# ScalarE's table load for exponentials, moved behind its copy of the turned q

## The chip, the cores and the metric

The kernel runs on one core of one Trainium2 chip. The metric is the device time of one execution in microseconds (us). Below, PE is TensorE (with PEld for its weight loads), DVE is VectorE, ACT is ScalarE, POOL is GpSimd and SP is SyncE, which issues the transfers.

## The reference

One attention layer with a post-norm on x of shape (8, 1024, 256), then two further layers, again with a post-norm. The change touches the two further layers only. With 8 heads of 64, a window of 128 keys and HID = 682, each of them computes:

```python
h = shift_token(x)
q, k, v = jnp.split(h @ wqkv, 3, axis=-1)            # 8 heads of 64
q, k = rotary_xpos(l2norm(q) * qs, l2norm(k) * ksc)
o = local_attention(q, k, v)                         # softmax over the own and the previous window
x = x + o @ wo
h = layernorm(shift_token(x)) * lg + lb
a, g = jnp.split(h @ w1 + b1, 2, axis=-1)
x = x + (a * jax.nn.gelu(g, approximate=False)) @ w2 + b2
```

So ScalarE needs exponentials for every tile (softmax) and a gelu for every tile (the gate g), and the two functions stand in different tables of that engine.

## The kernel before

The attention pass (the first 1.8 ms) is not touched. The pass of the two layers handles 128 tiles of 128 rows (64 for each layer) in a software pipeline: `plan_layers` writes out one list of steps, and every engine runs its own part of that list in that order, with semaphores between the engines. One turn s of the planning loop holds steps of several tiles: the projections of tile s, the turning of tile s-1, the softmax of tile s-2, the output of tile s-3, and the feed-forward part of a group of four tiles (`MGRP`), which is spread over four turns. A group's `mlp_in` has six parts of hidden units: parts 0 and 1 stand in the first of these turns, 2 and 3 in the second, 4 and 5 in the third; the fourth has the `mlp_out` steps. So three turns of four hold a pair of gelus.

Around the second gelu of a pair, the order is this:

- PE: `mlp_in` of the odd part (L911 to L913: six matmuls for the gate half g, then six for the half a; part 5 is a tail of 42 units and has one half with both in it, six matmuls), `turn_q` (L1054, four transposes), `project_k` (L911 to L913, six matmuls), `turn_k` (L1054, four transposes), `project_q` (six matmuls), `p_transpose` of part 2 (L1075, four transposes of softmax weights).
- ACT: gelu (L1224), the load of the exponentials' table, `turn_q`'s copy (L1182), four heads' worth of softmax in `exp` part 3 (L1197, two exponentials), `turn_k`'s copy (L1182), `p_transpose`'s copy (L1190).

All three transposing steps write one PSUM bank, `turn_bank`. Before each of them PE waits on `turn_taken` for the copy of the one before: `turn_k` waits for ACT's copy of q, `p_transpose` of part 2 for ACT's copy of k.

The table is loaded by a one-element activation into `table_warm`, ahead of which the compiler puts an ACT_TABLE_LOAD: one for Gelu ahead of each even part (L1219), one for Exp behind each odd part (L1228). The copies run under either table.

Of the kernel before, what the change touches and what calls it, by code (L numbers as in the profile page):

```python
# [10 lines left out]
ACT = mybir.ActivationFunctionType  # L11
# [630 lines left out]
ALL = 2 * TILES  # L642
# [153 lines left out]
def layers_pass(nc, both, x1_src, x2_scratch, out):  # L796


    with ExitStack() as ctx:
        def sb(name, shape, dt=F32):  # L800
            return ctx.enter_context(nc.sbuf_tensor(f"l_{name}", shape, dt))
# [3 lines left out]
        def sem(name):  # L805
            s = ctx.enter_context(nc.semaphore(f"l_{name}"))
            sems.append(s)
            return s
# [12 lines left out]
        exponent, zero_col, zero_row = both.exponent, both.zero_col, both.zero_row  # L821
# [7 lines left out]
        table_warm = sb("table_warm", [P, 1])  # L829
# [67 lines left out]
        warmed = sem("warmed")  # L897
# [8 lines left out]
        def tile_of(dram, n):  # L906
            return dram[n // T, n % T * P:(n % T + 1) * P, :]
# [7 lines left out]
        def tiles():  # L915
# [33 lines left out]
            def after(eng, semaphore, kind, n, part=0, per=1):  # L949

                if (kind, n, part) in made:
                    eng.wait_ge(semaphore, per * made[kind, n, part])

            def after_use(eng, semaphore, kind, n, part=0):

                if (kind, n, part) in used:
                    eng.wait_ge(semaphore, used[kind, n, part])

            def windows(t):

                return (0, 1) if t else (1,)
# [9 lines left out]
            with nc.Block() as block:  # L971
                @block.sync
                def _(sp):
                    for s in steps:
                        n = s.n
                        if s.kind == "load":
                            after_use(sp, out_taken, "wo", n - XS)
                            if n >= TILES:
                                sp.wait_ge(stored[n % MGRP], stores[n - TILES])
                            sp.dma_start(x[:, n % XS, :], tile_of(x2_scratch if n >= TILES else x1_src, n % TILES))\  # L980
                              .then_inc(x_loaded[n % XS], 16)
                            after(sp, by_cos_done, "rope_cos", n - 4)
                            after(sp, by_sin_done, "rope_sin", n - 4, per=2)
                            sp.dma_start(rope[:, n % 4].rearrange("p k w d -> p (k w d)"),
                                         both.rope_scratch[n // TILES, n % T * P:(n % T + 1) * P]).then_inc(rope_loaded[n % 4], 16)
                        if s.kind == "w_load":
                            if n >= STAGES:
                                sp.wait_ge(stage_hi, hi_count[n - STAGES])
                                sp.wait_ge(stage_lo, lo_count[n - STAGES])
                            for to, src in staged(n)[0]:  # L990
                                sp.dma_start(to, src).then_inc(stage_loaded[n % STAGES], 16)
                        if s.kind == "y_shift":

                            after_use(sp, out_taken, "wo", n)
                            after_use(sp, small_filled, "ln_transpose", n - 2)
                            to = normed[:, n % 2, P:D]
                            first = y[P - 1:P, (n - 1) % T, P:D] if n % T else zero_row[:]
                            sp.dma_start(to[0:1], first).then_inc(y_shifted[n % 2], 16)
                            sp.dma_start(to[1:P], y[0:P - 1, n % T, P:D]).then_inc(y_shifted[n % 2], 16)
                        if s.kind == "load_x1":  # L1000
                            if n - MGRP >= TILES:
                                sp.wait_ge(f_summed, made["mlp_out", n - MGRP, 0] - TILES)
                            sp.dma_start(x1_in[:, n % MGRP], tile_of(x1_src, n - TILES)).then_inc(x1_loaded[n % MGRP], 16)
                        if s.kind == "finish":
                            if n >= TILES:
                                sp.wait_ge(x_out_ready, s.count - TILES)
                            else:
                                after(sp, mlp_summed, "mlp_out", n)
                            sp.dma_start(tile_of(out if n >= TILES else x2_scratch, n % TILES), x_out[:, n % MGRP]).then_inc(stored[n % MGRP], 16)

                    for kind, done, per in (("finish", stored, 16), ("load_x1", x1_loaded, 16), ("load", x_loaded, 16),
                                            ("load", rope_loaded, 16), ("y_shift", y_shifted, 32)):
                        for k, semaphore in enumerate(done):
                            uses = sum(s.kind == kind and s.n % len(done) == k for s in steps)
                            if uses:
                                sp.wait_ge(semaphore, per * uses)
                    sp.wait_ge(stage_lo, lo_count[-1])
# [121 lines left out]

                @block.scalar  # L1140
                def _(act):
                    for s in steps:
                        n, t = s.n, s.n % T
                        if s.kind == "w_split":
# [34 lines left out]
                        if s.kind in ("turn_q", "turn_k"):  # L1179
                            act.wait_ge(turn_filled, s.use + 1)  # L1180
                            out = q_t[:] if s.kind == "turn_q" else k_t[:, :, n % 2, :]
                            act.copy(out, turn_bank.rearrange("p (k q) -> p k q", k=OC)).then_inc(turn_taken, 1)  # L1182
                        if s.kind == "p_transpose":
                            act.wait_ge(turn_filled, s.use + 1)

                            after(act, attend_done, "attend", n - 1, s.part // 2)
                            src = turn_bank.rearrange("p (h w q) -> p h w q", h=2, w=2)
                            out = probs_t[:, s.part].rearrange("p (h w) q -> p h w q", h=2)
                            keys = len(windows(t))
                            act.copy(out[:, :, 0:keys, :], src[:, :, 0:keys, :]).then_inc(turn_taken, 1)  # L1190
# [24 lines left out]
                        if s.kind == "mlp_in":  # L1215
                            if s.part % 2 == 0:
                                if s.count > 1:
                                    act.wait_ge(warmed, s.count - 1)
                                act.activation(table_warm[:], zero_col[:], ACT.Gelu).then_inc(warmed, 1)  # L1219
                            act.wait_ge(pair_filled, s.pair + 1)  # L1220
                            if s.count > 1:
                                act.wait_ge(hid_product, s.count - 1)
                            rows, of = (slice(0, P),) * 2 if s.part < FULL else (TAIL_ROWS, slice(0, TAIL))
                            act.activation(gate[rows, :], pair_banks[s.pair % 2][of, :], ACT.Gelu,  # L1224
                                           bias=b1_g[of, n // TILES, s.part:s.part + 1]).then_inc(gated, 1)
                            if s.part % 2:
                                act.wait_ge(warmed, s.count - 1)
                                act.activation(table_warm[:], zero_col[:], ACT.Exp).then_inc(warmed, 1)  # L1228

# [299 lines left out]
```

## Time and profile before

| what | before |
|---|---|
| three runs | 4415.21, 4417.81, 4424.78 us; median 4417.81 |
| the profiled execution | 4413.32 us, its span 4411.5 us |
| PE busy | 4181.2 us (95%) |
| DVE busy | 3524.4 us (80%) |
| ACT busy | 3090.3 us (70%) |
| POOL busy | 2225.9 us (50%) |
| mean granted clock of TensorE | 0.983 |

Busy shares are means over the whole span. The two layers take the stretch from about 1813 us to the end. Times in rows count from the span's start. A matmul's duration reaches past the start of the next one, since matmuls are pipelined: what PE loses is read from the starts.

### The profile page before, as it was taken

The numbers are of one execution on the slowest core, as the hardware profiler recorded it, in microseconds if no ns is written. First come the engines' busy times: TensorE is split into PE (matmuls) and PEld (weight loads), VectorE is DVE, ScalarE is ACT, GpSimd is POOL, SyncE is SP. The second block draws the span as 40 slices with busy tenths as digits, with TensorE's granted clock in tenths as the row PEclk, the third lists the DMA queues.
The fourth block names the chain that finished last, engine by engine and source line by source line (L and its number), as shares of the span: only waits on it lengthen the run. The fifth ranks groups of instructions, "written<-read, shape, count | busy, mean of one in ns | idle before, by whom it ended". The sixth has DMA issues, their size and how long they took to land.

```text
span 4411.5 us, 90095 instructions
## 1 busy us (share of the span) xinstructions
PE 4181.2 (95%) x28544; PEld 2565.2 (58%) x28544; DVE 3524.4 (80%) x8110; ACT 3090.3 (70%) x7003; POOL 2225.9 (50%) x3208
## 2 busy tenths in 40 slices
PE   5999999999999999699999999999999999999997
PEld 2223232323233322478787788877777878778886
DVE  4898989898988896477777777777788888888886
ACT  1687777777777787376767767676677676776764
POOL 6545454545555440355555555554455555555552
PEclk7999999999999999799999999999999999999998
DMA  3000000000000000100000000001111010110100
GB/s 83 11 11 21 11 21 11 22 10 23 9 24 17 7 16 11 54 29 25 25 22 28 24 25 25 21 29 35 33 37 32 28 33 28 35 32 28 33 23 27
DMA packets 133395, 112.52 MB, mean 26 GB/s; under 512 B 22440, under 2 KB 130896, under 8 KB 132944
## 3 DMA queue, kind: packets, MB, share of 16 engines
q1 hardware_dynamic: 128576, 106.23, 8.0%
q8 instruction: 251, 4.11, 0.4%
q10 hardware_dynamic: 4368, 0.54, 0.1%
q14 instruction: 200, 1.64, 0.1%
HBM read 70.55 MB, written 27.26 MB: 22 GB/s over the span
## 4 chain that ended last, share of the span: by engine, by line
PE 53%; ACT 3%; DVE 2%; POOL 1%; issue 1%; DMA 0%; SPq 0%; POOLq 0%; ACTq 0%; DVEq 0%
PE l_psum L911 11%; PE l_psum L913 10%; PE l_psum L912 10%; PE l_psum L1066 6%; PE l_psum L1092 5%; PE l_psum L1075 5%; PE l_psum L1054 2%; PE l_psum L1081 2%; PE l_psum L1107 1%; ACT L1228 1%; PE l_psum L1033 1%; ACT l_gate L1224 1%; DVE l_probs L1279 0%; POOL l_work_a L1391 0%; PE l_psum L1137 0%
## 5 line engine op out<-in xcount | busy, mean ns | idle before, releaser
L477 DVE TENSOR_REDUCE a_row_max<-a_psum 128x1 f32<-128x512 f32 x2048 | 1305.1, 682 | 95.4 <-PE a_psum L363 81.8
L431 ACT ACTIVATE a_probs<-a_psum 128x512 f32<-128x512 f32 x2048 | 1130.8, 605 | 351.0 <-PE a_psum L379 346.7
L363 PE MATMUL a_psum<-a_stacks 48*128 48x512 f16 x2048 | 682.7, 387 | 8.6 <-DVE a_row_max L477 7.1
L379 PE MATMUL a_psum<-a_stacks 50*128 50x512 f16 x2048 | 650.5, 382 | 17.5 <-ACT a_probs L431 15.2
L386 PE MATMUL a_psum<-a_probs,a_v_ones 128*17 128x512 f32 x4096 | 539.0, 598 | 0.0
L379 PEld LDWEIGHTS a_psum<-a_stacks 50*128 50x128 f16 x2048 | 151.5, 93 | 644.1 <-issue 543.1
L1197 ACT ACTIVATE l_probs<-l_probs,l_neg_max 128x256 f32<-128x256 f32 (+1 forms) x1024 | 496.5, 489 | 11.2 <-DVE l_neg_max L1279 11.2
L1391 POOL TENSOR_TENSOR l_work_a<-l_work_a,l_work_b 128x512 f32<-128x512 f32 x256 | 395.1, 1543 | 185.0 <-DVE l_work_a L1269 183.2
L1190 ACT COPY l_probs_t<-l_psum 128x512 f32<-128x512 f32 (+1 forms) x512 | 284.7, 556 | 277.0 <-PE l_psum L1075 272.8
L1279 DVE CUSTOM_DVE_ANT_0 l_probs<-l_psum,b_mask 128x256 f32<-128x256 f32 (+1 forms) x1024 | 355.2, 404 | 130.9 <-PE l_psum L1066 129.5
L1383 POOL TENSOR_TENSOR l_inv_norm<-l_clipped,b_exponent 128x16 f32<-128x16 f32 x128 | 375.8, 2936 | 10.7
L911 PE MATMUL l_psum<-b_wqkv,l_h_t 128*128 128x512 f32 x768 | 338.9, 441 | 8.6 <-issue 7.0
L1380 POOL TENSOR_SCALAR l_clipped<-l_squares_sum 128x16 f32<-128x16 f32 x128 | 33.5, 262 | 596.9 <-DVE l_squares_sum L1253 596.9
L1075 PE MATMUL l_psum<-b_ident,l_probs 128*128 128x128 f32 x1920 | 306.3, 279 | 11.3 <-ACT l_probs_t L1190 5.2
L1394 POOL TENSOR_TENSOR l_rot<-l_work_a,l_inv_norm 128x512 f32<-128x512 f32 x256 | 301.9, 1179 | 20.1
L913 PE MATMUL l_psum<-b_wqkv,l_h_t 128*128 128x512 f32 x768 | 306.2, 399 | 0.0
L912 PE MATMUL l_psum<-b_wqkv,l_h_t 128*128 128x512 f32 x768 | 305.8, 398 | 0.0
L1066 PE MATMUL l_psum<-l_k_t,l_q_t 64*128 64x256 f32 (+1 forms) x2048 | 278.9, 390 | 19.0 <-DVE l_neg_max L1279 10.7
L1335 DVE SCALAR_TENSOR_TENSOR l_hid_full<-l_psum,b_b_a,l_gate 128x512 f32<-128x512 f32 x192 | 144.4, 752 | 167.8 <-ACT l_gate L1224 107.0
L1224 ACT ACTIVATE l_gate<-l_psum,b_b_g 128x512 f32<-128x512 f32 x192 | 130.5, 680 | 204.4 <-PE l_psum L913 204.4
L1075 PEld LDWEIGHTS l_psum<-b_ident,l_probs 128*128 128x128 f32 x1920 | 220.8, 140 | 81.8 <-issue 36.7
L1092 PE MATMUL l_psum<-l_probs_t,l_v 128*64 128x128 f32 x3840 | 267.5, 280 | 0.5 <-ACT l_probs_t L1190 0.5
(164 smaller groups left out, 9973.0 us busy)
## 6 DMA issues: line engine op xcount, KB each, us to landing
l_x<-x_scratch SPq DMA_DIRECT2D x128, 128.0 KB, 5.1
l_rope<-rope_scratch SPq DMA_DIRECT2D x128, 128.0 KB, 4.5
a_x_in<-x SPq DMA_DIRECT2D x8, 1024.0 KB, 5.4
a_x_res<-x SPq DMA_DIRECT2D x8, 1024.0 KB, 5.3
x_scratch<-a_x_out SPq DMA_DIRECT2D x64, 128.0 KB, 1.8
x_scratch<-l_x_out SPq DMA_DIRECT2D x64, 128.0 KB, 4.3
l_x_in<-x_scratch SPq DMA_DIRECT2D x64, 128.0 KB, 4.5
out<-l_x_out SPq DMA_DIRECT2D x64, 128.0 KB, 1.7
```

Of the source, the lines that this page charges most:

```text
L363: pe.matmul(max_banks[s.n % 3], stacks[rows, s.slot, 0, pair, s.t * P:(s.t + 1) * P], stacks[rows, s.slot, 1, pair, s.part * HALF:(s.part ...
L379: pe.matmul(score_banks[s.n % 3], k_rows, q, start=True, stop=True).then_inc(scores_ready, 1)
L386: ins = pe.matmul(value_bank[32 * j:32 * j + VW, :], v_ones[:, s.par, t, s.g * GRP + j, :], probs[:, GRP * (s.n % 2) + ORDER.index(j), :], ...
L431: act.activation(probs[:, s.n % (2 * GRP)], score_banks[s.n % 3], ACT.Exp, scale=float(INV_SCALE)).then_inc(probs_ready, 1)
L477: dve.tensor_reduce(row_max[:, s.part, s.j, s.t:s.t + 1], max_banks[s.n % 3], AX.X, ALU.max, negate=True)\
L911: eng.matmul(out, left[0], right[0], start=first, stop=False)
L912: eng.matmul(out, left[0], right[1], start=False, stop=False)
L913: return eng.matmul(out, left[1], right[0], start=False, stop=final)
L1066: ins = pe.matmul(out.rearrange("p (w k) -> p w k", w=keys), q_t[rows, chunk, :], k_t[rows, chunk, 0:keys, :], start=True, stop=True)
L1075: ins = pe.transpose(turn_bank[:, at:at + P], probs[:, 2 * s.part + h, w * P:(w + 1) * P], ident[:])
L1092: ins = pe.matmul(attend_bank[rows, chunk * P:(chunk + 1) * P], v[:, (n - 1 + w) % 3, chunk * P + rows.start:chunk * P + rows.stop], probs ...
L1197: act.activation(probs[:, head, keys], probs[:, head, keys], ACT.Exp, scale=-1.0, bias=neg_max[:, n % 2, head:head + 1], accum_out=sums[:, ...
```

## The change

Behind an odd part of `mlp_in`, ACT no longer loads the table for exponentials directly. It remembers the count, and loads the table behind its copy of `turn_q` in the same turn. Where the turn has no `turn_q` any more (the end of the list), the load stays where it was. No other engine's program changes.

```diff
@@ -1139,6 +1139,7 @@
                 @block.scalar
                 def _(act):
+                    gelu_count = 0
                     for s in steps:
                         n, t = s.n, s.n % T
@@ -1180,6 +1181,10 @@
                             act.wait_ge(turn_filled, s.use + 1)
                             out = q_t[:] if s.kind == "turn_q" else k_t[:, :, n % 2, :]
                             act.copy(out, turn_bank.rearrange("p (k q) -> p k q", k=OC)).then_inc(turn_taken, 1)
+                            if s.kind == "turn_q" and gelu_count:
+                                act.wait_ge(warmed, gelu_count - 1)
+                                act.activation(table_warm[:], zero_col[:], ACT.Exp).then_inc(warmed, 1)
+                                gelu_count = 0
                         if s.kind == "p_transpose":
@@ -1223,7 +1228,9 @@
                             act.activation(gate[rows, :], pair_banks[s.pair % 2][of, :], ACT.Gelu,
                                            bias=b1_g[of, n // TILES, s.part:s.part + 1]).then_inc(gated, 1)
-                            if s.part % 2:
+                            if s.part % 2 and n + 7 + s.part // 2 < ALL:
+                                gelu_count = s.count
+                            elif s.part % 2:
                                 act.wait_ge(warmed, s.count - 1)
                                 act.activation(table_warm[:], zero_col[:], ACT.Exp).then_inc(warmed, 1)
```

## Rows read from the trace of the kernel before

**Rows 1.** Page, section 4: the chain that ended last, shares of the span by line.
```profile
PE l_psum L911 11%; PE l_psum L913 10%; PE l_psum L912 10%; PE l_psum L1066 6%; PE l_psum L1092 5%; PE l_psum L1075 5%; PE l_psum L1054 2%; PE l_psum L1081 2%; PE l_psum L1107 1%; ACT L1228 1%; PE l_psum L1033 1%; ACT l_gate L1224 1%; DVE l_probs L1279 0%; POOL l_work_a L1391 0%; PE l_psum L1137 0%
```
**Rows 2.** Waits of PE's weight loads: total us, times, longest.
```profile
PEld l_psum L1054 <- ACT l_q_t L1182: 27.3, 31, 1.2
...
PEld l_psum L1075 <- ACT l_k_t L1182: 1.0, 1, 1.0
```
**Rows 3.** Instructions of line 1228: count, duration in ns (min/median/max), first and last start.
```profile
L1228 ACT ACT_TABLE_LOAD  x96: 1283/1283/1283, 1938.1 to 4392.4; - x96
```
**Rows 4.** Timeline of ACT behind part 3: start us, us, engine, line, [idle before].
```profile
2980.53 0.69 ACT L1224 ACTIVATE l_gate<-l_psum,b_b_g 128x512 f32<-128x512 f32 x1 [2.07 <-PE l_psum L913]
2981.23 1.28 ACT L1228 ACT_TABLE_LOAD   x1
2982.53 0.20 ACT L1228 ACTIVATE l_table_warm<-b_zero_col 128x1 f32<-128x1 f32 x1
2982.64 0.57 ACT L1182 COPY l_q_t<-l_psum 128x512 f32<-128x512 f32 x1
...
2984.16 0.59 ACT L1182 COPY l_k_t<-l_psum 128x512 f32<-128x512 f32 x1
```
**Rows 5.** Timeline of PE, same place: turn_q, turn_k, p_transpose.
```profile
2981.69 0.60 PE L1054 MATMUL l_psum<-b_ident,l_rot 128*128 128x128 f32 x4
...
2983.52 0.60 PE L1054 MATMUL l_psum<-b_ident,l_rot 128*128 128x128 f32 x4
...
2985.36 0.60 PE L1075 MATMUL l_psum<-b_ident,l_probs 128*128 128x128 f32 x4
```
**Rows 6.** Timeline of ACT behind part 5 of the same group.
```profile
2999.92 0.68 ACT L1224 ACTIVATE l_gate<-l_psum,b_b_g 42x512 f32<-42x512 f32 x1 [2.07 <-PE l_psum L913]
...
3002.02 0.57 ACT L1182 COPY l_q_t<-l_psum 128x512 f32<-128x512 f32 x1
3002.49 0.51 ACT L1197 ACTIVATE l_probs<-l_probs,l_neg_max 128x256 f32<-128x256 f32 x1
...
3003.49 0.57 ACT L1182 COPY l_k_t<-l_psum 128x512 f32<-128x512 f32 x1
```
**Rows 7.** Timeline of PE, same place: end of project_k, turn_k, p_transpose.
```profile
3001.35 0.39 PE L912 MATMUL l_psum<-b_wqkv,l_h_t 128*128 128x512 f32 x1
3001.57 0.40 PE L913 MATMUL l_psum<-b_wqkv,l_h_t 128*128 128x512 f32 x1
3002.64 0.66 PE L1054 MATMUL l_psum<-b_ident,l_rot 128*128 128x128 f32 x4 [0.67 <-ACT l_q_t L1182]
...
3004.54 0.60 PE L1075 MATMUL l_psum<-b_ident,l_probs 128*128 128x128 f32 x4
```
**Rows 8.** Timeline, all engines, behind a part 5 with short exponentials.
```profile
2921.73 1.28 ACT L1228 ACT_TABLE_LOAD   x1
...
2923.15 0.39 PE L913 MATMUL l_psum<-b_wqkv,l_h_t 128*128 128x512 f32 x1
...
2923.60 0.40 ACT L1197 ACTIVATE l_probs<-l_probs,l_neg_max 128x128 f32<-128x128 f32 x1
...
2923.75 0.66 PE L1054 MATMUL l_psum<-b_ident,l_rot 128*128 128x128 f32 x4 [0.22 <-ACT l_q_t L1182]
...
2924.28 0.19 ACT L1197 ACTIVATION_READ_ACCUMULATOR l_probs<-l_probs,l_neg_max 128x1 f32 x1
```
**Rows 9.** Timeline of PE, then ACT, in a turn without gelus: turn_q, its copy.
```profile
3022.84 0.60 PE L1054 MATMUL l_psum<-b_ident,l_rot 128*128 128x128 f32 x4
3023.48 0.59 ACT L1182 COPY l_q_t<-l_psum 128x512 f32<-128x512 f32 x1 [3.05 <-PE l_psum L1054]
```
**Rows 10.** Stretches: us, busy us of the engines, granted clock, DMA share, GB/s.
```profile
3001.00:3009.00 8.00, 7.33 (x58) 5.60 (x56) 6.03 (x19) 6.73 (x18) 0.96 (x3) 1.00 0.15 42
3033.00:3039.00 6.00, 5.88 (x22) 4.10 (x24) 4.40 (x13) 3.26 (x11) 3.89 (x3) 0.50 0.61 210
```
**Rows 11.** Timeline of DVE behind the place of rows 4: the mask and maximum of the next scores.
```profile
2987.06 0.42 DVE L1279 CUSTOM_DVE_ANT_0 l_probs<-l_psum,b_mask 128x256 f32<-128x256 f32 x1 [0.82 <-PE l_psum L1066]
```

## The prediction

> **What bounds the kernel now.** First the page's chain of work that ended last: its lines are PE's one after the other, and the first of another engine is L1228, ACT's load of the exponentials' table, with 1%, some 44 us of 4411.5, next to the gelu (L1224) [rows 1]. So the load lies on the path somewhere. Then the waits of PE's weight loads: PE waits 31 times for ACT's copy of q and once for its copy of k [rows 2], though there are 96 loads [rows 3]. The path goes through the load in one place of three, then. The timelines show which. Behind part 3, PE runs the second half of the part beside gelu and load and then keeps on: turn_k starts at 2983.52 with no wait [rows 5], after a q copy that ended at 2982.64 + 0.57 = 2983.21 [rows 4]. Behind part 5, which has no second half, turn_k waits: the last matmul of project_k starts at 3001.57, turn_k only at 3002.64 [rows 7], 0.05 behind the end of the q copy (3002.02 + 0.57 = 3002.59) [rows 6]. Matmuls of this kind start 0.22 to 0.24 apart (3001.35 to 3001.57 there), so PE loses 1.07 - 0.23 = 0.84 us here. That is the cost the change is placed to remove.
>
> **How many places.** 32 groups have three loads each. A load moves where a turn_q stands in its turn (the condition n + 7 + part // 2 < 128): behind part 1 for 31 groups, behind parts 3 and 5 for 30 each. I call the first 61 the early places and the other 30 the tail places; half of these (15) have exponentials of 128 keys instead of 256 (the first tile of a sequence) [rows 8]. Five loads stay.
>
> **Early places (61): what moves and what is late next.** Number and kind of instructions are unchanged; nothing is removed, no transfer is touched and no other engine's queue. In the new order the q copy goes first, when turn_q is there: it ends at 2981.69 + 0.60 = 2982.29 [rows 5], the copy follows 0.04 later and takes 0.59 when it waited [rows 9], so it runs from 2982.33 to 2982.92. It ends 0.29 earlier than before, which is worth nothing, since PE did not wait for it. Gelu had ended at 2981.22 [rows 4], so from there to 2982.33 ACT now idles: this is the cover that is lost. Before, 1.28 us of load ran in that gap beside PE's matmuls. The load now runs 2982.93 to 2984.21 (0.01 behind the instruction ahead of it, as behind the gelu), the one-element activation starts 1.30 after the load (2984.23) and the next instruction 0.11 after that (2984.34) [rows 4]: the exponentials. From their start to the k copy is 3003.49 - 3002.49 = 1.00 [rows 6], so the k copy starts at 2985.34 and ends at 2985.93, where it ended at 2984.75 before [rows 4]. It is 1.18 late. Queued behind it for PE is p_transpose of part 2, which needs the one bank: it started at 2985.36 [rows 5], straight behind project_q, with 0.56 us to spare (2984.75 + 0.05 to 2985.36). Now it starts at 2985.93 + 0.05 = 2985.98: 0.62 late. A group of four transposes that waited takes 0.66 instead of 0.60 [rows 7, 5], so PE is 0.68 behind afterwards. PE runs its list in order, so everything behind shifts by this.
>
> The sum: 61 x 0.68 = 41.5 us.
>
> Also behind the late exponentials: DVE's reciprocal of their sums and what is queued behind it on DVE, two normalising instructions and then the bias of the next scores. The exponentials' end moves from about 2984.2 to 2985.5; the scores' instruction came at 2987.06 after 0.82 idle [rows 11], and it moves with PE by 0.68 itself. From 2985.5 to there, three short instructions have 2.2 us. I cost the delay at nothing; if that cover were gone, DVE would be late by 1.2 - 0.82 = 0.4 a place.
>
> **Tail places (30).** Gelu ends at 3000.60 [rows 6], and the q copy can follow at once: 3000.62 to 3001.19. turn_k no longer waits, and PE could be 0.84 earlier. But load and activation now stand between q copy and exponentials, so these start no sooner than before: load 3001.20, activation 3002.50, exponentials 3002.61 (3002.49 before), k copy 3003.61 to 3004.18, p_transpose at 3004.23 instead of 3004.54 [rows 7]. The wait for the q copy is exchanged for one for the k copy: 0.31 earlier, less 0.06 for transposes that waited, 0.25; if the copy overlaps the gelu by the 0.11 that two instructions overlap elsewhere [rows 4], 0.35. I take 0.30 for the 15 full ones: 4.5 us. In the 15 short ones the path behind q is: gelu's end 2921.71, copy to 2922.30, load from 2922.31, exponentials at 2923.72, and from their start to the last instruction of them plus 0.10 is 2924.28 - 2923.60 + 0.10 = 0.78 [rows 8]: k copy 2924.50 to 2925.09. Here PE is the later one: turn_k could start at 2923.15 + 0.23 = 2923.38 instead of 2923.75, so the gain is 0.37, and 0.06 for transposes that don't wait: 0.43 x 15 = 6.5 us.
>
> **The unknown cost.** No load stands behind a copy from PSUM in this trace. Behind the gelu it begins 0.01 after the end [rows 4]. Low bound: it overlaps the copy by 0.11 as ordinary instructions do; then 61 x 0.57 - 12.6 = +22 us. High bound: each place costs some 0.08 more (a semaphore check and one more visible transposing delay): 61 x 0.76 - 8 = +38. I take the sum with 0.01, the row of the same instruction: 41.5 - 4.5 - 6.5 = +30.5 us. On the profiled execution that is 4413.32 + 30.5 = 4443.8; this one lay 4.5 under the median of the runs, so against the median 4417.81 I get 4448 us, +0.7%.
>
> **A page against the rows.** In this trace the switch costs 1.30 us from the load's start to the activation's start, and the next instruction comes 0.11 later [rows 4]. The Trainium skill, "ScalarE: Activation LUTs", section "What ACT_TABLE_LOAD costs", gives about 1283 ns for the load, which rows 3 confirm, and about 1380 ns of drain on top, which no row here shows. With that drain behind each moved load the sum would be an estimated 30.5 + 91 x 1.38, about +156 us; the rows speak against it. The same page's section "Rules for kernel authors" has the cost hang on the number of switches, which here stays the same; that is the second rival below.
>
> **Rivals.** (1) Faster, if the k copy is not late enough to matter. It decides at 0.56 us: up to that, p_transpose does not see it. This would be so if ACT fetched the table while it waits for turn_q or beside the copy, so that of the 1.18 less than 0.56 is left. Then the early places cost nothing, and the tail places give 15 x 0.90 + 15 x 0.43 = 20 us: 4398. For it: the chain names L1228. Against it: in the rows a load never starts before the end of what stands ahead. (2) No change, 4418: the same loads of 1.283 us [rows 3], as many as before, each somewhere in ACT's free 30%; or the compiler puts the load ahead of the copy, so that the change doesn't do what it says. Against it: both orders put the load between two instructions for which PE waits in turn. (3) Slower, but partly given back: PE loses 0.68 behind part 3, and if in the following turn it waits for something that hasn't shifted, up to 30 x 0.68 = 20 us come back: 4428 to 4438. Against it: what PE waits for there hangs on gelus and copies that follow PE itself. (4) PE's new pauses bring its clock down. Around 3033 us the granted clock is 0.50, that is 1.2 of 2.4 GHz, for 6 us, behind pauses of over a microsecond; around the 0.84 us pause of rows 7 it stays 1.00 [rows 10]. With 3 us lost at each early place this would be +180 us.
>
> **How the numbers follow.** The forecast, 4448, has 0.79; its own range is 4440 to 4456 by the bounds (22 to 38), with the spread of the runs 4436 to 4460. Rival 3 has 0.07, rival 2 0.07, rival 1 0.05, rival 4 (with the page's drain) 0.02. The range 4428 to 4460 takes in the forecast and rival 3. A measurement of this kernel can tell about 0.2%, 9 us, from no change. Faster by more: 0.05. Within: 0.08 (rival 2 and a little of rival 3). Slower: 0.87.
>
> **What would show it.** In the profile after: PE's waits at turn_k for the q copy go from 31 to one or none; p_transpose (L1075 before) waits for the k copy some 76 times (61 and the 15 full tail places) instead of once; the load's line leaves the chain through the tail places and enters it behind parts 1 and 3, with the exponentials and the k copy behind it. Per early place p_transpose starts about 3.65 us after the q copy's start. The prediction is wrong if the k copy ends less than 0.6 later than before, or if PE's wait there is as long as I say and the total doesn't move.

## The result, and the profile after

| | before | after |
|---|---|---|
| median (six runs each) | 4417.58 us | 4445.51 us |
| lowest to highest | 4410.1 to 4424.78 | 4435.64 to 4451.16 |
| profiled execution (span) | 4413.32 (4411.5) | 4448.98 (4447.2) |
| forecast | | 4448 (4428 to 4460) |

The ratio of after to before is 1.0059, with a 95% interval of 1.0048 to 1.007: slower by 27.9 us between the medians, where 30.5 were forecast. Between the two profiled executions there are 35.7 us, but 7.7 of these lie ahead of anything that the change touches: the first copy of a turned q starts at 1813.8 us before and at 1821.5 after, and the first moved load only at 1947.8. What is left, 28.0, agrees with the medians.

Line 1182 of before is line 1183 after (the q and k copies), the moved load is L1186, the exponentials are L1202. First the waits, PE's and PE's weight loads (total us, times, longest), which answer to rows 2:

```profile
PE l_psum L1075 <- ACT l_k_t L1183: 31.9, 76, 2.3
...
PEld l_psum L1075 <- ACT l_k_t L1183: 67.6, 91, 2.6
...
PEld l_psum L1054 <- ACT l_q_t L1183: 0.9, 1, 0.9
```

The waits for the q copy are gone, 31 to 1. In their place PE waits for the k copy, 76 times where the prediction said "some 76"; its weight loads, which run ahead of the matmuls, wait at all 91 moved places.

Then an early place, the one that answers to rows 4. ACT's timeline:

```profile
3000.54 0.69 ACT L1229 ACTIVATE l_gate<-l_psum,b_b_g 128x512 f32<-128x512 f32 x1 [2.07 <-PE l_psum L913]
3002.34 0.59 ACT L1183 COPY l_q_t<-l_psum 128x512 f32<-128x512 f32 x1 [1.11 <-PE l_psum L1054]
3002.95 1.28 ACT L1186 ACT_TABLE_LOAD   x1
3004.24 0.20 ACT L1186 ACTIVATE l_table_warm<-b_zero_col 128x1 f32<-128x1 f32 x1
3004.35 0.49 ACT L1202 ACTIVATE l_probs<-l_probs,l_neg_max 128x256 f32<-128x256 f32 x1
...
3005.33 0.56 ACT L1183 COPY l_k_t<-l_psum 128x512 f32<-128x512 f32 x1
```

and PE's, which answers to rows 5:

```profile
3001.70 0.60 PE L1054 MATMUL l_psum<-b_ident,l_rot 128*128 128x128 f32 x4
...
3003.53 0.60 PE L1054 MATMUL l_psum<-b_ident,l_rot 128*128 128x128 f32 x4
...
3005.14 0.40 PE L913 MATMUL l_psum<-b_wqkv,l_h_t 128*128 128x512 f32 x1
3005.95 0.66 PE L1075 MATMUL l_psum<-b_ident,l_probs 128*128 128x128 f32 x4 [0.41 <-ACT l_k_t L1183]
```

The reader is to see three things. Behind the gelu ACT now idles 1.11 us waiting for the q copy's input; before, the load stood in this gap. PE's turn_k starts 1.83 us behind its turn_q in both kernels (3003.53 - 3001.70; 2983.52 - 2981.69 in rows 5), so the earlier q copy brought nothing. And p_transpose starts 4.25 us behind turn_q (3005.95 - 3001.70) instead of 3.67 (2985.36 - 2981.69): 0.58 late, 0.06 behind the end of the k copy (3005.33 + 0.56). In the chain of work that ended last the detour is plain (start, us, what):

```profile
3001.87 0.45 PE l_psum L1054 x4
3002.32 0.02 issue
3002.34 0.59 ACT l_q_t L1183
3002.93 0.02 issue
3002.95 1.28 ACT L1186
...
3004.35 1.08 ACT l_probs L1202 x4
3005.43 0.48 ACT l_k_t L1183
3005.91 0.04 issue
3005.95 0.66 PE l_psum L1075 x4
```

The path leaves PE at turn_q, goes through the whole of ACT's list, and comes back at p_transpose. In rows 1 the load had 1% of the chain and ACT's exponentials and k copies none that show; after, the page gives "ACT L1186 2%; ACT l_probs L1202 2%" and 1% each to the q and the k copy.

Last a tail place, which answers to rows 6 and 7, ACT and then PE:

```profile
3020.56 0.68 ACT L1229 ACTIVATE l_gate<-l_psum,b_b_g 42x512 f32<-42x512 f32 x1 [2.07 <-PE l_psum L913]
3021.27 0.59 ACT L1183 COPY l_q_t<-l_psum 128x512 f32<-128x512 f32 x1
3021.88 1.28 ACT L1186 ACT_TABLE_LOAD   x1
...
3024.27 0.56 ACT L1183 COPY l_k_t<-l_psum 128x512 f32<-128x512 f32 x1
```
```profile
3022.22 0.39 PE L913 MATMUL l_psum<-b_wqkv,l_h_t 128*128 128x512 f32 x1
3022.46 0.60 PE L1054 MATMUL l_psum<-b_ident,l_rot 128*128 128x128 f32 x4
...
3024.09 0.40 PE L913 MATMUL l_psum<-b_wqkv,l_h_t 128*128 128x512 f32 x1
3024.88 0.66 PE L1075 MATMUL l_psum<-b_ident,l_probs 128*128 128x128 f32 x4 [0.39 <-ACT l_k_t L1183]
```

turn_k starts 0.24 behind the last matmul of project_k: the pause of 0.84 is gone. 2.4 us later p_transpose waits for the k copy and gives most of it back.

### The profile page after: what moved, and what is told of

Read it like the earlier page. It is cut to its first block, busy times and chain, and to the rows that moved or that the text cites. A ratio compares the mean times of both kernels' runs of the same rounds, so it can differ in the third digit from the quotient of the medians.

```text
span 4447.2 us, 90095 instructions
## 1 busy us (share of the span) xinstructions
PE 4200.6 (94%) x28544; PEld 2564.8 (58%) x28544; DVE 3523.9 (79%) x8110; ACT 3093.5 (70%) x7003; POOL 2222.2 (50%) x3208
## 4 chain that ended last, share of the span: by engine, by line
PE 49%; ACT 7%; DVE 2%; issue 1%; POOL 1%; DMA 0%; SPq 0%; POOLq 0%; ACTq 0%; DVEq 0%
PE l_psum L911 9%; PE l_psum L913 9%; PE l_psum L912 9%; PE l_psum L1066 6%; PE l_psum L1075 5%; PE l_psum L1092 5%; ACT L1186 2%; ACT l_probs L1202 2%; PE l_psum L1054 2%; PE l_psum L1081 2%; PE l_psum L1107 1%; ACT l_q_t L1183 1%; ACT l_k_t L1183 1%; PE l_psum L1033 1%; DVE l_probs L1286 0%
## 5 line engine op out<-in xcount | busy, mean ns | idle before, releaser
L1202 ACT ACTIVATE l_probs<-l_probs,l_neg_max 128x256 f32<-128x256 f32 (+1 forms) x1024 | 495.1, 487 | 11.2 <-DVE l_neg_max L1286 11.2
L1195 ACT COPY l_probs_t<-l_psum 128x512 f32<-128x512 f32 (+1 forms) x512 | 284.5, 556 | 233.8 <-PE l_psum L1075 229.4
L1066 PE MATMUL l_psum<-l_k_t,l_q_t 64*128 64x256 f32 (+1 forms) x2048 | 278.5, 390 | 18.8 <-DVE l_neg_max L1286 10.6
```

What stands on the lines that cost most here:

```text
L1066: ins = pe.matmul(out.rearrange("p (w k) -> p w k", w=keys), q_t[rows, chunk, :], k_t[rows, chunk, 0:keys, :], start=True, stop=True)
L1202: act.activation(probs[:, head, keys], probs[:, head, keys], ACT.Exp, scale=-1.0, bias=neg_max[:, n % 2, head:head + 1], accum_out=sums[:, ...
```

## The experiments

All were compared with the kernel before on the same chip. "Early places" and "tail places" are those of the prediction.

**The two halves by themselves.** First the tail places alone:

```diff
-                            if s.part % 2 and n + 7 + s.part // 2 < ALL:
+                            if s.part == 5 and n + 7 + s.part // 2 < ALL:
```

> Only the loads behind part 5 (30 tail places) move behind the q copy; those behind parts 1 and 3 stay directly behind the gelu. My theory (PE's wait for the q copy is exchanged for a shorter one for the k copy): 15 x 0.25 + 15 x 0.44 = 10 us faster than before, a ratio of 0.9977; PE waits for the k copy at the 15 full tail places, hardly ever for the q copy. Rival (the tail places give back the whole pause, 0.84 and 0.37 us and the 0.06 of transposes that waited): 20 us faster, 0.9955. Rival (the total hangs on the number of loads): no change, 1.000.

Measured: 4406.05 us against 4418.58, a ratio of 0.9976 (0.9966 to 0.9985), 12.5 us faster. PE waits 16 times for the k copy and once for the q copy:

```profile
PE l_psum L1075 <- ACT l_k_t L1183: 6.9, 16, 0.8
...
PE l_psum L1054 <- ACT l_q_t L1183: 1.0, 1, 1.0
```

The exchange of waits is what happens; the rivals' 0.9955 and 1.000 lie outside the interval.

Then the early places alone:

```diff
-                            if s.part % 2 and n + 7 + s.part // 2 < ALL:
+                            if s.part in (1, 3) and n + 7 + s.part // 2 < ALL:
```

> Only the loads behind parts 1 and 3 (61 early places) move; those behind part 5 stay. My theory: each early place loses 0.60 to 0.62 us, 61 x 0.61 = 37 us slower than before, a ratio of 1.0084; PE's waits for the q copy stay at 31, and 61 for the k copy come to them. Rival (the loss behind part 3 comes back in the next turn, where PE waits behind part 5): 17 to 20 us slower, 1.004 to 1.0045. Rival (the loss sits in the tail places): no change.

Measured: 4456.95 us, a ratio of 1.0089 (1.0074 to 1.0103), 38.4 us slower. PE waits 61 times for the k copy and still 31 times for the q copy:

```profile
PE l_psum L1075 <- ACT l_k_t L1183: 25.9, 61, 2.3
...
PE l_psum L1054 <- ACT l_q_t L1183: 14.2, 31, 0.7
```

The 38.4 is what 61 early places amount to with nothing given back in the following turn; the rival's 1.004 to 1.0045 lies outside the interval. The halves add up: +38.4 - 12.5 = +25.9 against +27.9 for the whole change.

**Is it the late k copy?** The next two kernels keep the load behind the q copy and take the k copy out from behind the exponentials. ScalarE goes through the same steps in another order:

```diff
+                    order, held = [], []
                     for s in steps:
+                        if s.kind == "exp" and s.part == 3 and s.n >= 6 and s.n + 1 < ALL and s.n % MGRP == 0:
+                            held.append(s)
+                        else:
+                            order.append(s)
+                        if s.kind == "turn_k":
+                            order += held
+                            held = []
+                    for s in order:
```

Here with the tail places alone (with the first diff above):

> As the run with the tail places alone, but ScalarE also copies the turned k ahead of the exponentials of part 3 there: q copy, load, k copy, exponentials. My theory: the k copy is no longer late, PE runs on at its own pace, 15 x 0.90 + 15 x 0.43 = 20 us faster than before, a ratio of 0.9955; PE's waits for q and k copies are down to one or two. Rival (the late exponentials, through DVE's sums, become the new wait): 0 to 10 us faster, with PE's spread or the next scores waiting for DVE.

Measured: 4398.67 us against 4418.58, a ratio of 0.9958 (0.9944 to 0.9971), 19.9 us faster than before. It has the lowest median of all kernels here, 47 us under the changed one. PE's waits for the two copies are down to one each. A tail place of it, ACT and then PE (L1192 are the copies, L1195 the load):

```profile
2986.88 0.59 ACT L1192 COPY l_q_t<-l_psum 128x512 f32<-128x512 f32 x1
2987.48 1.28 ACT L1195 ACT_TABLE_LOAD   x1
2988.78 0.20 ACT L1195 ACTIVATE l_table_warm<-b_zero_col 128x1 f32<-128x1 f32 x1
2988.89 0.57 ACT L1192 COPY l_k_t<-l_psum 128x512 f32<-128x512 f32 x1
2989.35 0.51 ACT L1211 ACTIVATE l_probs<-l_probs,l_neg_max 128x256 f32<-128x256 f32 x1
```
```profile
2987.84 0.40 PE L913 MATMUL l_psum<-b_wqkv,l_h_t 128*128 128x512 f32 x1
2988.08 0.60 PE L1054 MATMUL l_psum<-b_ident,l_rot 128*128 128x128 f32 x4
...
2989.95 0.60 PE L1075 MATMUL l_psum<-b_ident,l_probs 128*128 128x128 f32 x4
```

Neither of the two transposes waits: from turn_k to p_transpose it is 1.87 us, as in rows 5 (1.84). The load (2987.48 to 2988.76) stands beside the end of PE's project_k, its turn_k and the start of its project_q, and holds none of them up.

Now with all 91 loads moved, and the order changed in all three turns (`s.n % MGRP != 1` in place of `== 0`):

> As the changed kernel (all 91 loads behind the q copy), but ScalarE copies the turned k ahead of the exponentials of part 3 in all these turns. My theory (the late k copy, and only it, makes the early places dear): the early places cost nothing, the tail places give 20 us: 0.9955 of before, as the run with the tail alone. Rival (it is the late exponentials or the load itself that costs, not the k copy): the early places still lose most of 37 us, 10 to 27 us slower than before, 1.002 to 1.006.

Measured: 4402.74 us, a ratio of 0.9966 (0.9952 to 0.9979), 15.8 us faster than before. With the same loads behind the same q copies as in the changed kernel, moving the k copy alone is worth 43 us. The loss at the early places was the late k copy. (The new order with no load moved was not run; in the kernel before, PE waited for the k copy once, 1.0 us in all [rows 2], so it had next to nothing to win there.) The median is 4 us above that of the run with the tail alone; the two intervals overlap, but the trace shows a small part of the rival: the exponentials end later, DVE's sums come later, and PE's spreading of them (L1081) waits 16 times instead of once:

```profile
PE l_psum L1081 <- DVE l_inv_wide L1303: 6.0, 16, 3.0
```

The 15 new waits are 0.20 us each, one behind every second place of part 3, and 13 of the turns in which they stand are 0.13 us longer than before. The full tail places gain some 0.80 there, where they gain 0.90 with the tail alone.

**Does any delay do it, and from where on?** The kernel before, with no load moved; between the q copy and the exponentials of an early place ScalarE gets a number of one-element exponentials, each waiting for the one ahead:

```diff
+        pad = sb("pad", [P, 1])
...
+                            if s.kind == "turn_q" and n >= MGRP + 3 and (n + 1) % MGRP < 2:
+                                for _ in range(2):
+                                    if pads:
+                                        act.wait_ge(padded, pads)
+                                    act.activation(pad[:], zero_col[:], ACT.Exp).then_inc(padded, 1)
+                                    pads += 1
```

> The kernel before (all loads directly behind the gelu), with two one-element exponentials, one waiting for the other, between ScalarE's q copy and the exponentials of part 3 at the 61 early places; they leave the result as it is. They make the k copy later by an estimated 0.4 to 0.5 us, under the 0.56 that it has to spare. My theory (only a k copy that is late by more than that costs, whatever made it late): no change, within 0.1% of before. Rival (every delay on ScalarE ahead of the k copy costs PE as much): 61 x 0.45 = 27 us slower, 1.006. Rival (what costs is the table's load behind the q copy, not the delay): no change.

Measured: 4434.36 us against 4418.6, a ratio of 1.0038 (1.0024 to 1.0051): a miss, 16 us slower where I expected none. With six:

> The same with six one-element exponentials in place of two: no table load moves, but the k copy is an estimated 1.3 to 1.4 us later, about as much as by the moved load or a little more. My theory: the early places lose what goes over 0.56 and the 0.06 of transposes that waited, 0.75 to 0.85 us, 61 x 0.8 = 49 us slower than before, a ratio of 1.011. Rival (the load itself costs): no change, 1.000. Rival (every delay costs): 61 x 1.35 = 82 us, 1.019.

Measured: 4472.85 us, 1.0129 (1.0111 to 1.0148), 54 us slower, again more than expected. The step from two to six, 38 us or 0.63 a place, is of the size that the theory gives; the 16 us of the first run are not. In the trace with two, PE waits for the k copy once, as before, and all turns are longer, those without a pad too (by 0.1 to 0.3 us). What the two kernels share and no theory spoke of is the new tile: it stands in the middle of the list, so every tile behind it has moved on by 32 bytes. Two more runs put the tile behind all others, and one has only the tile.

```diff
         f_rstd = sb("f_rstd", [P, MGRP, 1])
+        pad = sb("pad", [P, 1])
```

> As the run with two one-element exponentials, but their output tile is allocated behind all others, so that no other tile's place in the local memory changes. That run's 16 us stood in every turn, also in those without them, with no wait of PE for the k copy. If the place of the tiles was the cause and my theory holds (a k copy late by 0.3 to 0.4 us, under 0.56, is free): 0 to 4 us slower than before (0.06 of turn time at 61 places at the most), 1.000 to 1.001. Rival (late copies on ScalarE cost PE, through other waits than that for the k copy): 16 us again, 1.0038.

Measured: 4420.03 us against 4418.76, 1.0004 (0.9995 to 1.0012). The k copy starts 1.80 us behind the q copy's start instead of 1.52 (rows 4), so 0.28 late, and costs nothing:

```profile
2986.86 0.57 ACT L1185 COPY l_q_t<-l_psum 128x512 f32<-128x512 f32 x1
2987.33 0.44 ACT L1190 ACTIVATE l_pad<-b_zero_col 128x1 f32<-128x1 f32 x2
...
2988.66 0.56 ACT L1185 COPY l_k_t<-l_psum 128x512 f32<-128x512 f32 x1
```

> Six one-element exponentials with the tile behind all others. My theory: 61 x 0.65 to 0.70 us = 40 to 43 us slower than before, 1.009 to 1.0097, with 61 waits of PE for the k copy. Rival (place of the tiles has nothing to do with it): 54 us as with the tile in the middle, 1.0122.

Measured: 4462.44 us, 1.0099 (1.0083 to 1.0116), 43.7 us slower. The k copy is 2.74 behind the q copy, 1.22 late:

```profile
2990.92 0.57 ACT L1185 COPY l_q_t<-l_psum 128x512 f32<-128x512 f32 x1
2991.39 1.38 ACT L1190 ACTIVATE l_pad<-b_zero_col 128x1 f32<-128x1 f32 x6
...
2993.66 0.56 ACT L1185 COPY l_k_t<-l_psum 128x512 f32<-128x512 f32 x1
```

1.22 less 0.56 to spare is 0.66, and 0.06 for the transposes that waited makes 0.72; 61 x 0.72 = 43.9. That this meets the 43.7 so closely is in part luck: the turns of the trace are 0.65 us longer across part 1 and some 0.68 across part 3, about 41 us for the 61 places. PE waits 61 times for the k copy, as expected (29.0 us in all), and the rival's 1.0122 lies outside the interval. So a delay of 0.28 is free, one of 1.22 costs about what goes over 0.56, and no table load is needed for it: in the early places all that counts of the load is how long it makes the k copy wait.

> The kernel before with one more tile of one element, never used, allocated behind table_warm: all tiles behind it move on by 32 bytes, no instruction is added. If the place of the tiles costs: 12 to 16 us slower, 1.003 to 1.0036. If it was the added activations or their semaphore: no change.

Measured: 4434.95 us, 1.0042 (1.0029 to 1.0054), 16.2 us slower, without one more instruction. That is the whole loss of the first run with two pads (15.8). Between the two runs with six pads (54.3 and 43.7 us) the place of the tile makes 10.6; why it makes less there is open.

## Why the prediction was right

- **The path through the load in one place of three.** Held: the waits of rows 2 told the place, and the tail places alone gave the 0.9976 that this exchange of waits amounts to.
- **Early places.** The k copy ended 1.13 us later than before, counted from turn_q's start (1.18 forecast), and p_transpose started 3.61 behind the q copy's start (3.65 forecast). The loss was forecast as 0.68 a place. From one turn's turn_q to the next, the after profile has 0.59 more across part 1 and 0.62 to 0.63 across part 3, the same in every regular group. The term was 0.06 to 0.09 too large: I took the exponentials' stretch as 1.00 and the k copy as 0.59, and they took 0.98 (3005.33 - 3004.35) and 0.56; and I used the place behind part 3 for all 61, where the one behind part 1 costs 0.03 less.
- **Tail places.** 0.30 and 0.43 forecast; across the same turns 0.25 (full) and 0.41 on the mean (short exponentials, mostly 0.39 to 0.43) less. The lower of the two readings of the full ones held: the q copy started 0.03 behind the gelu's end (3020.56 + 0.68 to 3021.27), it did not overlap it.
- **The sum.** 30 x 0.59 + 30 x 0.62 - 15 x 0.25 - 15 x 0.41 = 26.4, and the end of the list, where the 61st early place stands, is another 1.2 longer: 27.6 of the 28.0 us between the profiles. The rest lies in single turns outside this pattern, above all where the second layer begins. Against the forecast's 30.5 the early places cost less (37.5 for 41.5) and the tail places give less (9.9 for 11.0), so the two errors cancel in part.
- **The unknown cost**, a load behind a copy from PSUM: it began 0.02 behind the copy's end (3002.34 + 0.59 to 3002.95), as behind the gelu (0.01 in rows 4), so the value of the sum held, and neither of the bounds. The drain of about 1380 ns that the Trainium skill ("ScalarE: Activation LUTs", section "What ACT_TABLE_LOAD costs") puts on top of the load does not show in this trace: the one-element activation starts 1.29 us behind the load's start (3002.95 to 3004.24). By that drain the change would have cost an estimated 156 us.
- **What is queued behind on DVE.** Costing it at nothing held: the reciprocal waits 0.88 us for the late exponentials, but the scores' instruction (rows 11) still waits for PE and not for DVE's own work, now 0.99 us instead of 0.82:

```profile
3005.46 0.20 DVE L1291 RECIPROCAL l_inv_sums<-l_sums 128x8 f32<-128x8 f32 x1 [0.88 <-ACT l_probs L1202]
...
3007.70 0.42 DVE L1286 CUSTOM_DVE_ANT_0 l_probs<-l_psum,b_mask 128x256 f32<-128x256 f32 x1 [0.99 <-PE l_psum L1066]
```

- **The rivals.** Faster, with the k copy not late enough: this describes the run with the tail places and the k copy first (0.9958), not the change. No change by the number of loads: five kernels with the same loads lie between 4399 and 4457 us. Given back in the next turn: the early places alone lost all their 38 us. A lower clock: the granted clock of both stretches shown above is 1.00, with the pauses in them (and 0.99 over the whole pass behind the first moved load, before and after):

```profile
3001.00:3009.00 8.00, 7.59 (x54) 5.75 (x54) 5.12 (x18) 5.98 (x13) 1.18 (x3) 1.00 0.14 41
3020.00:3028.00 8.00, 7.58 (x55) 5.52 (x53) 6.38 (x21) 6.50 (x13) 2.39 (x3) 1.00 0.14 42
```

## What to carry to other kernels

A fixed cost such as the table load here (1.28 us) belongs in a gap in which its engine waits anyway; moving it behind the wait takes it out of its cover, even if the instruction that is moved ahead gets done earlier. Before moving work on an engine that isn't the bottleneck, look at the next two things that the bottleneck waits for from it, and at how long each may be late (here 0.56 us): the first wait can go away and the second take its place. And treat each place by itself: the same line was hidden at 61 places and exposed at 30, and the version with the lowest median moves only the 30, and the k copy with them.

## What the runs showed of the hardware

One unused tile of a single element a partition, which moved the tiles behind it by 32 bytes, made the kernel 16.2 us (0.4%) slower. It is the place of the tile, not one more tile: behind all others, with two pads on top, it cost nothing that shows (1.0004). Part of the loss stands in the matmuls with 256 columns that read `l_hid`, which stands behind the new tile and moved (`l_w` stands ahead of it): they took 4 to 5 ns longer each. Before, and with the tile (line numbers are one higher; busy us, mean ns):

```profile
L911 PE MATMUL l_psum<-l_w,l_hid 128*128 128x256 f32 x620 | 181.3, 292 | 6.2 <-DVE l_neg_max L1279 3.5 <-DVE l_hid_tail L1342 2.7
L912 PE MATMUL l_psum<-l_w,l_hid 128*128 128x256 f32 x620 | 172.5, 278 | 0.0
L913 PE MATMUL l_psum<-l_w,l_hid 128*128 128x256 f32 x620 | 172.0, 277 | 0.0
```
```profile
L912 PE MATMUL l_psum<-l_w,l_hid 128*128 128x256 f32 x620 | 183.2, 296 | 6.2 <-DVE l_neg_max L1280 3.5 <-DVE l_hid_tail L1343 2.7
L914 PE MATMUL l_psum<-l_w,l_hid 128*128 128x256 f32 x620 | 175.1, 282 | 0.0
L913 PE MATMUL l_psum<-l_w,l_hid 128*128 128x256 f32 x620 | 174.9, 282 | 0.0
```

The three lines together are 7.4 us longer (525.8 to 533.2), under half of the 16.2; where the rest lies was not followed up, and why 32 bytes matter was not tried. What follows for experiments holds without it: a tile that a test adds should stand behind all others.
